# VectorE's selection copy and bias split placed before the second batch's key remainder

**Profiler page.** How to read it: one execution, slowest core, us unless ns; L and a number is a source line. 1 busy time by engine, 2 the same in 40 slices (tenths; PEclk the granted TensorE clock), 3 DMA queues, 4 the chain that set the end, 5 groups by cost and what they waited for, 6 DMA issues and landing times.

```text
span 896.3 us, 16440 instructions
## 1 busy us (share of the span) xinstructions
PE 642.2 (72%) x5505; PEld 432.1 (48%) x5506; DVE 512.1 (57%) x1336; ACT 343.3 (38%) x608; POOL 388.5 (43%) x598
## 2 busy tenths in 40 slices
PE   2478889855888898554787833789999856199970
PEld 1356666524666666342444412455555535166640
DVE  2777776615877886465333343788887745601113
ACT  1145545432466655312433310255545541043320
POOL 3244555334445543424777723233222001467771
PEclk9999999975799999855999975699999985589995
DMA  6523324700000000010111235323333001021115
GB/s 197 101 54 73 66 57 113 265 1 1 1 2 2 0 1 1 1 47 19 49 49 45 49 101 140 65 52 60 63 54 56 8 1 48 21 48 42 46 44 153
DMA packets 45952, 49.19 MB, mean 55 GB/s; under 512 B 7956, under 2 KB 38500, under 8 KB 44286
## 3 DMA queue, kind: packets, MB, share of 16 engines
q1 hardware_dynamic: 40766, 38.86, 17.9%
q0 software_dynamic: 5120, 9.46, 4.0%
HBM read 34.39 MB, written 14.42 MB: 54 GB/s over the span
## 4 chain that ended last, share of the span: by engine, by line
PE 47%; DVE 23%; issue 10%; DMA 7%; POOL 6%; ACT 4%; SPq 3%; POOLq 0%; DVEq 0%; ACTq 0%
DVE row_max L1189 7%; PE OT L1728 7%; PE W L1674 6%; PE ST L1957 3%; PE ST L1913 3%; PE ST L1705 3%; ACT PT L927 3%; PE W L1652 2%; PE W L1677 2%; PE OT L1968 2%; PE W L1968 2%; DMA PT<-token_rows,in_from 1%; POOL PT L690 1%; PE W L1617 1%; DVE QS L1172 1%
## 5 line engine op out<-in xcount | busy, mean ns | idle before, releaser
L1189 DVE TENSOR_REDUCE row_max<-W 128x4 f32<-128x512 f32 (+1 forms) x320 | 205.5, 684 | 67.5 <-PE W L1677 47.4
L1674 PE MATMUL W<-KS,QS 96*128 96x256 bf16 (+1 forms) x768 | 136.2, 270 | 33.1 <-DVE QS L1172 8.5
L927 ACT ACTIVATE PT<-ST,exp_shift 128x768 f32<-128x768 f32 x128 | 110.1, 899 | 49.8 <-PE ST L1707 49.8
L1674 PEld LDWEIGHTS W<-KS,QS 96*128 96x128 bf16 x768 | 72.9, 102 | 75.2 <-issue 19.3
L1728 PE MATMUL OT<-PT,VA 128*32 128x256 f32 (+1 forms) x1536 | 89.1, 349 | 11.2 <-POOL PT L695 5.8
L1705 PE MATMUL ST<-QS,KS 128*128 128x256 bf16 x384 | 82.4, 275 | 9.1 <-DVE QS L1208 7.2
L1677 PE MATMUL W<-const_b 128*128 128x128 bf16 x512 | 86.1, 229 | 0.0
L927 ACT ACTIVATE PT<-ST 128x1024 f32<-128x1024 f32 x64 | 62.8, 1022 | 34.9 <-PE ST L1709 34.7
L1728 PEld LDWEIGHTS OT<-PT,VA 128*32 128x32 f32 x1536 | 40.2, 109 | 47.4 <-issue 10.9
L690 POOL TENSOR_SCALAR_AFFINE_SELECT PT<-PT 128x508 f32<-128x508 f32 x64 | 41.2, 645 | 46.2 <-ACT PT L927 46.1
L695 POOL TENSOR_SCALAR_AFFINE_SELECT PT<-PT 128x512 f32<-128x512 f32 x64 | 40.5, 640 | 42.1 <-ACT PT L927 41.0
(11 more groups left out here) (236 smaller groups left out, 1277.6 us busy)
## 6 DMA issues: line engine op xcount, KB each, us to landing
KS<-k_parts SPq DMA_DIRECT2D x96, 128.0 KB, 3.6
w_sb<-block_out SPq DMA_DIRECT2D x16, 256.0 KB, 4.2
k_parts<-k_part SPq DMA_DIRECT2D x96, 32.0 KB, 1.9
ctxT<-in_ctx SPq DMA_DIRECT2D x16, 128.0 KB, 3.1
w_sb<-in_L_ffn_w SPq DMA_DIRECT2D x2, 1024.0 KB, 6.7
cf_sb<-in_L_ffn_c_fc SPq DMA_DIRECT2D x1, 2048.0 KB, 15.5
token_rows<-tokens SPq DMA_DIRECT2D x8, 256.0 KB, 2.3
block_out<-zero_row SPq DMA_DIRECT2D x1, 2048.0 KB, 9.0
```

Of the source, the lines that this page charges most:

```text
L927: act.activation(PT[p % 4][:, :, 0:L.cols], ST[p % 2][:, :, 0:L.cols], ACT.Exp, bias=exp_shift[:] if L.causal else 0.0, scale=L.scale).the ...
L1189: dve.tensor_reduce(row_max[:, i, h:h + k], bank[:, 0:k * t].rearrange("p (h t) -> p h t", t=t), AX.X, ALU.max).then_inc(s["w_dve"], 1)
L1674: last = pe.matmul(bank[:, j * t:(j + 1) * t], QS[m.par][0:MROW, h // L.per_group, i * P:(i + 1) * P], KS[L.slot(m)][0:MROW, h, 0:t], star ...
```

**Timings so far.**

- time, median of 3 runs: 904.08 us (903.55 to 904.76)
- the profiled execution's own time: 898.16 us
- its span in the trace: 896.3 us
- mean granted TensorE clock: 0.878 of full speed
- TensorE busy (matmul): 642.2 us, 72%
- VectorE busy: 512.1 us, 57%
- GpSimd busy: 388.5 us, 43%
- ScalarE busy: 343.3 us, 38%

**Reference program.**

```python
# x, ctx: (8, 256, 128); 16 heads of 8
def xattn0(x, ctx):                      # x is layer-normalised
    q, k, v = heads(x @ Wq.T), heads(ctx @ Wk.T), heads(ctx @ Wv.T + bv)
    scores = einsum('bhsd,bhtd->bhst', q, k) / sqrt(8)
    scores = where(mask, -inf, scores)   # mask: t >= s, (0, 0) let through
    return merge(einsum('bhst,bhtd->bhsd', softmax(scores), v)) @ Wo.T + bo

x = x + xattn0(layernorm(x), ctx)
x = x + ffn0(layernorm(x))               # latent attention, 8 experts, top 2
x = x + xattn1(layernorm(x), ctx)        # with rotary tables and all biases
x = x + ffn1(layernorm(x))               # 8 experts, top 2, capacity 640
```

**Modification.** The call of `keys` for the layer's stacked keys moves from before to after the block that runs once. In that one step VectorE copies the selection block and splits the biases first, and then computes the remainder of batch 1's keys. In every other step the order is the same as before, and no instruction is added or taken away.

```diff
                 if m:
                     maxima(m, half + half * 2 // 3, 2 * half)
                     minus_max(m)
-                if g and L.stacked and not L.late:
-                    keys(g)
                 if L.name == "a0" and f and f.first():
                     pick_maxima(dve)
                     dve.wait_ge(loaded["small"], 16 * N_SMALL)
                     split_biases(dve)
+                if g and L.stacked and not L.late:
+                    keys(g)
```

**Predicted.** Nothing was taken as throughput-bound where the change acts: VectorE's one-time work lay on the path to TensorE's first row scores. Starting these 5.5 us earlier gave 904.08 - 5.5 = 898.6 us, range 896.2 to 901.2.

**Outcome.** The kernel now needs 0.94% less time.

The changed kernel takes 895.54 us (median of 4 runs, 894.94 to 896.22), the kernel before 903.9 us in the same comparison: 8.4 us less, ratio 0.9906 with a 95% interval of 0.9889 to 0.9923. The profiled execution of the changed kernel took 895.91 us, with a span of 894.0 us. Timed again on another occasion, the changed kernel had a ratio of 0.9916 (0.9892 to 0.9941). The forecast was 898.6 us, with a range of 896.2 to 901.2: the direction was right, the size too small, and the time lies 0.7 us under the range.

A forecast was written before the change was run, and what follows sets the result against it.

The forecast's parts named there:

- the work fits into the idle time: VectorE before batch 1's key remainder: selection copy and bias split, 7.85 us, fit the idle 18.27 to 26.45, ending about 26.1.
- the query copy follows the key remainder at once, at 26.9 us: VectorE: key remainder stays near 26.45, and batch 0's query copy follows at about 26.9 instead of 34.8 us.
- the landing of batch 0's keys is the next bound: Last fetch, issued by 26.2, lands a median 3.6 us later, about 29.8; first row scores start about 30.1 us.
- The term: TensorE's first row scores start at about 30.1 instead of 35.62 us, a gain of 5.5 us.
- batch 1's keys just hold: SyncE goes on 3.0 us earlier; batch 1's last fetch lands at about 43.0, just ahead of its need at about 43.5.
- the layers behind shift as a whole: Later layers keep the whole 5.5 us gain: 904.08 - 5.5 = 898.6 us.

**Why the prediction had the direction right and the size too small.**

**The main cause.** VectorE's one-time work, the selection copy and the bias split, stood between batch 1's key remainder and the copy of batch 0's queries, and TensorE's first row scores waited for it. Ahead of the key remainder VectorE had 8.18 us of idle time, in which ScalarE waited for batch 0's keys to be stored. The change puts the work into that idle time, which shrinks to 0.76 us, and TensorE's first row scores start at 29.34 us instead of 35.62. Each part counts by itself: with the selection copy alone moved ahead the kernel took 900.62 us and the first row scores came 1.94 us earlier; with the bias split alone 897.8 us and 4.94 us, against 902.85 us for the kernel before. Together that is 6.9 us of earlier start, where the whole change brought 6.2 and 6.6. With both moved and the split done twice, the row scores went back by 5.45 us and the time by 4.65 us against the changed kernel: idle time is free only as far as it reaches.

**That the work fits into the idle time** was right. It was forecast to end at 26.1 us and ended at 26.13. It only just fits: in a second trace of the changed kernel it ended at 26.48, behind ScalarE's high part (26.33), and the key remainder followed at once, at 26.52.

**That the query copy follows the key remainder at once, at 26.9 us,** was wrong: it came at 28.50. TensorE first turns the queries into the PSUM bank that held batch 1's keys, so the turn waits for the key remainder and the query copy waits 1.18 us for the turn. That link was to be had from the kernel and was left out.

**That the landing of batch 0's keys is the next bound, at 29.8 us, with row scores at 30.1,** was the step that failed. A median of 3.6 us to landing, over all fetches of the kernel, was added to an issue time. The fetches of that stretch took 2.7 to 4.4 us, and this one took 2.7, in the trace that the prediction read as well as in the changed kernel, where it landed near 29.0. The row scores ran at 29.34, 0.15 us behind the end of the query copy, the same distance as before the change, and right behind TensorE's projections. The real bound was the chain of key remainder, turn, query copy. The term was sized at 5.5 us and measured 6.2 to 6.6. With it the sum would have come to 897.5 to 897.9 us, still 2 us above the measured 895.54: the sum also took the earlier start for the whole gain, and what came on top of it is only in part explained (below).

**That batch 1's keys just hold** was right in its outcome, with more room than the 0.5 us that the prediction gave them: SyncE went on 2.56 us earlier and not 3.0, the last fetch started at 39.4 and landed 2.8 us later, near 42.2 instead of 43.0, and the row scores that need it started at 44.38 instead of 43.5. Even with SyncE's copies as late as in the kernel before (29.77 us) and the row scores 4.9 us earlier, as the run with the bias split alone had them, batch 1's first row scores started without a wait for a DMA; only the next key remainder waited 0.80 us, which TensorE felt as 0.9 us.

**That the layers behind shift as a whole** was right where the granted clock is the same: VectorE's reciprocal of the softmax sums is 6.25 us earlier near 65 us, and again near 175 us. What the prediction did not see is how much the clock differs between executions of one program. It read a trace whose execution took 898.16 us, beside timed runs of 903.55 to 904.76. A second trace of the kernel before had a granted clock of 0.89 instead of 1.00 between 30 and 60 us and lost 1.5 us there, and another 4.2 us later. A range around 898.6 us that knew of this spread would have reached further down.

**What stays open.** The medians fell by 8.4 us in both comparisons of the changed kernel (intervals of 7.0 to 10.0 and of 5.3 to 9.8 us), and the earlier start explains 6.2 to 6.6 of them. Where the other 2 us can lie is seen from three stretches of the traces, two of the kernel before and two of the changed kernel:

- From the first row scores to VectorE's first reciprocal of the softmax sums, near 65 us: 33.81 and 35.38 us before, 33.84 and 33.97 after. On the means, 0.7 us are gained here.
- From there to the eighth reciprocal, near 185 us: 120.0 us in all of them, and in the traces of the other three kernels too. Nothing is gained here.
- From there to the end of the span: 706.9 and 711.1 us before, 710.8 and 708.9 after. Two traces of the same program lie further apart here than what is to be explained.

The first stretch differs by TensorE's pace. Matmuls of 128 columns start 0.107 us apart at first and 0.06 us apart later. The wide spacing lasts 1.2 and 2.1 us from the first row scores in two traces of the changed kernel, where TensorE comes to them without a pause, and about 3 and 5.2 us in two traces of the kernel before, where it was idle for 6.6 us ahead of them. But the pause does not settle it: with the bias split done twice there was no pause either, and the wide spacing lasted about 3.3 us, as long as with the bias split alone moved, where the pause was 1.1 us. Nor is such a gain kept: in the first trace of the changed kernel the shift goes from 6.28 us at the first row scores to 6.69 at the end of that batch, and is 6.25 at the reciprocal, because the wide spacing comes back from 41.0 to 44.1 us. The runs in which TensorE had no pause ahead of the row scores gained 1.8 to 2.6 us more than their earlier start, the two with a pause only 0.1 to 0.3; whether the absence of the pause buys a better clock later was not shown, and the cause of the last 1 to 2 us stays open.

The wide and the narrow spacing are what the Trainium skill states (TensorE: Matmul & The Clock Gate, "Part 1: The HAM clock gate"): 106.7 ns from start to start for 128 columns at 1.2 GHz and 55.6 ns at 2.4 GHz, which the 0.107 and 0.06 us of these traces agree with.

**What to carry to other kernels.**

Look for idle time that ends at a fixed outside event, here a DMA's landing, and for one-time work that stands behind it in the engine's order: moved ahead it is free up to the length of the idle time, and work beyond it puts the start back: 5.45 us of row scores, and 4.65 us of time, for the split done a second time. After the move the next bound is found by following each operand of the waiting instruction, the PSUM bank's last reader too, and a median landing time is no bound for one particular transfer, whose own landing stands in the trace (2.7 us here, where the median was 3.6). Before a time is forecast from a trace, compare the traced execution with the timed runs: here it was 6 us faster than their median, and the change itself moved 8.4 us.

**What the runs showed of the hardware that was not expected.**

VectorE's selection copy and GpSimd's work hold one another up. The copy runs from 26.90 to 29.19 us in the kernel before and from 17.95 to 20.66 in the changed kernel. The timeline of GpSimd in the kernel before, then in the changed kernel:

```profile
18.94 0.67 POOL L675 TENSOR_TENSOR parts<-rest,parts 128x256 bf16<-128x256 f32 x1
27.00 2.44 POOL L628 CAST k_part<-rest 128x256 bf16<-128x256 f32 x1 [7.40 <-DVE rest L1116]
```
```profile
17.90 0.61 POOL L662 CAST parts<-rest 128x512 bf16<-128x512 f32 x1
18.59 2.60 POOL L675 TENSOR_TENSOR parts<-rest,parts 128x256 bf16<-128x256 f32 x1
27.45 0.40 POOL L628 CAST k_part<-rest 128x256 bf16<-128x256 f32 x1 [6.27 <-DVE rest L1116]
```

Whichever GpSimd instruction meets the copy takes about 2 us longer: before, the cast of batch 1's keys (2.44 us instead of 0.40), after, a subtraction of batch 0's queries (2.60 instead of 0.67), which ends 0.53 us behind the copy, at 21.19. There it costs nothing, since TensorE turns those queries only at 27.38. The copy, too, takes 2.71 us instead of 2.29 where it starts while a GpSimd cast is running. The Trainium skill states the rule (SBUF — State Buffer, "Who interferes with whom"): a copy of VectorE can use the port pair that it shares with GpSimd, the first one to start holds the pair for its whole instruction, and the other one waits. The lengthening on both sides agrees with it.

Executions of the same kernel spread over 6 us (899.71 to 905.67 for before), with mean granted clocks between 0.867 and 0.878: in the traces, the stretches at the lower clock begin and end differently from one execution to the next.
